# A graph transformer layer: the order of the operations of VectorE, TensorE and ScalarE is changed, and VectorE's unit words are packed

### What does this kernel compute?

```python
x = _layernorm(x + L0(x, edge_index, ...))
# L1, on its input x
q = (x @ Wq + bq).reshape(n, H, C)
k = (x @ Wk + bk).reshape(n, H, C)
v = (x @ Wv + bv).reshape(n, H, C)
e = (edge_attr @ We).reshape(-1, H, C)
k_j = k[src] + e
v_j = v[src] + e
logits = jnp.sum(q[dst] * k_j, axis=-1) / np.sqrt(C)
m = jax.ops.segment_max(logits, dst, num_segments=n)
ex = jnp.exp(logits - m[dst])
denom = jax.ops.segment_sum(ex, dst, num_segments=n)
agg = jax.ops.segment_sum((ex / denom[dst])[..., None] * v_j, dst, num_segments=n)
conv = agg.reshape(n, D) + x @ Wskip + bskip
h = _ln(conv + x, g1, b1)
ffn = jax.nn.gelu(h @ Wf1 + bf1, approximate=False) @ Wf2 + bf2
return _ln(ffn + h, g2, b2)
```

### What does the change do?

In the second layer each engine gets a new order. A step of VectorE was newmax, ke, top, scan, drop, ve, top_low, scaled, low, prod, acc, shifted, logit, wgt, and becomes newmax, scaled, top, scan, drop, ke, top_low, ve, acc, shifted, prod, low, logit, wgt. A step of ScalarE was top_high, last_hot (of unit s+2), high, scale, unit, hot_t, hot_f, exp, and becomes top_high, scale, high, unit, hot_t, exp, hot_f, last_hot (of unit s+3). A step of TensorE was sum, run, top, hot_t, hot (p_y), node, e, last_hot, q, lt, and becomes sum, run, top, hot_t, e, node, hot, last_hot, lt, q. Where an operation waits for several semaphores, their order changes too. In both layers the table that VectorE reads holds one 16-bit word for a unit (the group's number plus one) in place of two 32-bit words; the eight words of eight units are loaded together, and the two values that a unit needs are worked out from its word at that unit. In the second layer this stands between prod and low; in the first, where the load stood. GpSimd writes each group one slot further on in the ring. The diff is cut to its core: of blocks that only moved, the lines with the operation and its last waits.

```diff
@@ -565,8 +562,8 @@
...
-        self.need = [nc.vector.alloc_register(f"{name}_need{i}") for i in range(RING)]
-        self.unit = [nc.vector.alloc_register(f"{name}_unit{i}") for i in range(2 * RING)]
+        self.words = [nc.vector.alloc_register(f"{name}_word{i}") for i in range(RING)]
+        self.need, self.at = (nc.vector.alloc_register(name + n) for n in ("_need", "_at"))
...
-                    out=self.rows[:, slot, t, :], out_offset=None, in_=self.table,
+                    out=self.rows[:, (slot + 1) % RING, t, :], out_offset=None, in_=self.table,
...
-    def load_units(self, dve, first):
-        dve.load(self.unit, self.k.dreg[0:1, bass.ds(first, RING), :].rearrange("a o c -> a (o c)"))
-        for i in range(RING):
-            dve.reg_alu(self.need[i], self.unit[2 * i + 1], 1, ALU.max)
-
-    def slot(self, dve, i):
-        return dve.snap(self.unit[2 * i], min_val=0, max_val=RING - 1)
-
-    def wait_landed(self, dve, i):
-        dve.wait_ge(self.landed, dve.snap(self.need[i], min_val=1, max_val=GROUPS))
+    def advance(self, dve, j, i):
+
+        if i == 0:
+            dve.load(self.words, self.k.need[0:1, bass.ds(j, RING)])
+        dve.reg_alu(self.need, self.words[i], 1, ALU.max)
+        dve.reg_alu(self.at, self.words[i], RING - 1, ALU.bitwise_and)
+
+    def slot(self, dve):
+        return dve.snap(self.at, min_val=0, max_val=RING - 1)
+
+    def wait_landed(self, dve):
+        dve.wait_ge(self.landed, dve.snap(self.need, min_val=1, max_val=GROUPS))
         gate(dve, self.passed)
...
@@ -1125,59 +1123,58 @@
...
-                if has(s, 3, UNITS) and n3 == 0:
-                    gather.load_units(dve, s + 3)
...
                     dve.wait_ge(node_mm, s + 1)
                     nc.vector.tensor_reduce(out=newmax[:, b, :], in_=p_node[:, :, :].rearrange("p t h -> p h t"), op=ALU.max, axis=AX.X).then_inc(newmax_done, 1)
-                if has(s, 3, UNITS):
-                    gather.wait_landed(dve, n3)
-                    dve.wait_ge(e_mm, s + 4)
...
-                    here = gather.rows[:, bass.ds(slot, 1), :, :].rearrange("p o t c -> p (o t) c")
-                    nc.vector.tensor_tensor(ke[:, c, :, :], here[:, :, 0:D], p_e[:, :, :], ALU.add).then_inc(ke_done, 1)
+                if has(s, -1, UNITS):
+                    dve.wait_ge(scale_done, s)
+                    nc.vector.tensor_tensor(scaled[:, :, :], u.acc[:, (p - 2) % RING, :, :],
...
                     nc.vector.scalar_tensor_tensor(out=top[:, b, :], in0=top[:, c, :], scalar=u.unit[:, p, 2:3], in1=newmax[:, b, :],
...
                     dve.wait_ge(lt_mm, s + 2)
-                    dve.wait_ge(blk_in[n], laps(s + 1, n, RING, 32))
                     nc.vector.tensor_tensor_scan(runmax[:, c, :], neg[:, n, :], p_lt, -3.0e38, ALU.add, ALU.max).then_inc(run_done, 1)
...
                     nc.vector.tensor_tensor(drop[:, b, :], top[:, c, :], top[:, b, :], ALU.subtract).then_inc(drop_done, 1)
...
+                    gather.wait_landed(dve)
+                    dve.wait_ge(e_mm, s + 4)
...
+                    nc.vector.tensor_tensor(ke[:, c, :, :], here[:, :, 0:D], p_e[:, :, :], ALU.add).then_inc(ke_done, 1)
...
+                    dve.wait_ge(top_high_done, s + 1)
+                    nc.vector.tensor_tensor(top_low[:, b, :], top[:, b, :], top_high[:, b, :], ALU.subtract).then_inc(top_low_done, 1)
...
                         dve.wait_ge(wgt_done, s)
                     nc.vector.tensor_tensor(ve[:, (p + 3) % 4, :, :, 0:C], here[:, :, D:].rearrange("p t (h c) -> p t h c", h=H),
...
+                if has(s, -1, UNITS):
...
+                    dve.wait_ge(sum_mm, s)
+                    nc.vector.tensor_tensor(u.acc[:, q, :, :], scaled[:, :, :], p_sum.rearrange("p (h c) -> p h c", h=H), ALU.add).then_inc(u.acc_done, 1)
...
-                    dve.wait_ge(top_high_done, s + 1)
-                    nc.vector.tensor_tensor(top_low[:, b, :], top[:, b, :], top_high[:, b, :], ALU.subtract).then_inc(top_low_done, 1)
...
-                    dve.wait_ge(scale_done, s)
-                    nc.vector.tensor_tensor(scaled[:, :, :], u.acc[:, (p - 2) % RING, :, :],
...
-                    dve.wait_ge(high_done, s + 2)
-                    nc.vector.tensor_tensor(low[:, c, :, :], p_run, high[:, c, :, :], ALU.subtract).then_inc(low_done, 1)
+                    dve.wait_ge(top_mm, s + 1)
+                    nc.vector.tensor_tensor(shifted[:, b, :, :], logit[:, p, :, :], p_top, ALU.subtract).then_inc(shifted_done, 1)
...
                     dve.wait_ge(q_mm, s + 3)
                     nc.vector.tensor_tensor(prod[:, :, :].rearrange("p (t h) c -> p t (h c)", t=TILES), ke[:, b, :, :], p_q[:, :, :], ALU.mult).then_inc(prod_done, 1)
-                if has(s, -1, UNITS):
...
-                    dve.wait_ge(scaled_done, s)
...
-                    nc.vector.tensor_tensor(u.acc[:, q, :, :], scaled[:, :, :], p_sum.rearrange("p (h c) -> p h c", h=H), ALU.add).then_inc(u.acc_done, 1)
...
-                    dve.wait_ge(top_mm, s + 1)
-                    nc.vector.tensor_tensor(shifted[:, b, :, :], logit[:, p, :, :], p_top, ALU.subtract).then_inc(shifted_done, 1)
+                if has(s, 4, UNITS):
+                    gather.advance(dve, s + 4, n4)
...
+                    dve.wait_ge(high_done, s + 2)
+                    nc.vector.tensor_tensor(low[:, c, :, :], p_run, high[:, c, :, :], ALU.subtract).then_inc(low_done, 1)
...
                     nc.vector.tensor_reduce(out=logit[:, n2, :, :].rearrange("p t h -> p (t h)"), in_=prod[:, :, :], op=ALU.add, axis=AX.X).then_inc(logit_done, 1)
...
                         wgt[:, p, :, :, :], ve[:, p % 4, :, :, :], p_w.unsqueeze(3).to_broadcast([P, TILES, H, HC]), ALU.mult).then_inc(wgt_done, 1)
...
-            staggered(dve, 3, 1, step)
+            staggered(dve, 4, 1, step)
...
@@ -1194,45 +1191,43 @@
...
                     nc.scalar.copy(top_high[:, b, :], top[:, b, :]).then_inc(top_high_done, 1)
...
-                    act.wait_ge(last_hot_mm, s + 3)
...
-                    nc.scalar.activation(last_hot[:, n2, :, :], p_x[:, :, :], ACT.Relu, bias=one).then_inc(last_hot_done, 1)
...
+                    nc.scalar.activation(scale[:, b, :], drop[:, b, :], ACT.Exp, bias=u.unit[:, p, 2:3]).then_inc(scale_done, 1)
...
                     nc.scalar.copy(high[:, c, :, :], p_run).then_inc(high_done, 1)
...
-                    nc.scalar.activation(scale[:, b, :], drop[:, b, :], ACT.Exp, bias=u.unit[:, p, 2:3]).then_inc(scale_done, 1)
...
                     unit_scalars(nc, act, k, u, s + 4, n4, scale_done)
...
+                    act.wait_ge(hot_t_mm, s + 5)
                     nc.scalar.activation(hot_t[:, n4, :, :], p_x[:, :, :], ACT.Relu, bias=one).then_inc(hot_t_done, 1)
...
-                    nc.scalar.activation(hot_f[:, n3, :, :], p_y[:, :, :], ACT.Relu, bias=one).then_inc(hot_f_done, 1)
...
-                    act.wait_ge(shifted_done, s + 1)
...
+                    act.wait_ge(shifted_done, s + 1)
                     nc.scalar.activation(p_w, shifted[:, b, :, :], ACT.Exp).then_inc(exp_done, 1)
...
+                    nc.scalar.activation(hot_f[:, n3, :, :], p_y[:, :, :], ACT.Relu, bias=one).then_inc(hot_f_done, 1)
...
+                    act.wait_ge(last_hot_mm, s + 4)
+                    nc.scalar.activation(last_hot[:, n3, :, :], p_x[:, :, :], ACT.Relu, bias=one).then_inc(last_hot_done, 1)
...
                 if has(s, -1, UNITS):
...
                     pe.wait_ge(wgt_done, s)
...
                         last = nc.tensor.matmul(p_sum, hot_f[:, q, t, :], wgt[:, q, t, :, :].rearrange("p h c -> p (h c)"),
...
+                    pe.wait_ge(run_done, s + 2)
...
                     nc.tensor.transpose(p_run_flat[:, :], runmax[:, c, :], k.ident[0:TILES * H, 0:TILES * H]).then_inc(run_mm, 1)
...
                     pe.wait_ge(top_low_done, s + 1)
...
                         nc.tensor.matmul(p_top[:, t, :], hot_t[:, p, t, :], top_high[:, b, :], start=True, stop=False)
                         last = nc.tensor.matmul(p_top[:, t, :], hot_t[:, p, t, :], top_low[:, b, :], start=False, stop=True)
...
                     nc.tensor.matmul(p_x[:, :, :].rearrange("p t e -> p (t e)"), node_code[:, n4, 0, :], code[:, n4, :], start=True, stop=True).then_inc(hot_t_mm, 1)
+                    pe.wait_ge(e_in[n4], laps(s + 4, n4, RING, 16))
...
+                        pe.wait_ge(ve_done, s + 4)
...
+                        last = nc.tensor.matmul(p_e[:, 2 * i:2 * i + 2, :].rearrange("p t c -> p (t c)"), attr[:, n4, i, :], k.we[:, :], start=True, stop=True)
...
+                    pe.wait_ge(low_done, s + 2)
+                    nc.tensor.matmul(p_node[:, :, :].rearrange("p t h -> p (t h)"), one_row[:, :], less_far[:, :], start=True, stop=False)
...
+                        nc.tensor.matmul(p_node[:, t, :], last_hot[:, n, t, :], far[:, :], start=False, stop=False)
```

(152 more changed lines are left out.)

25 lines of the change are left out of this document (2 added, 23 removed).

### What did one profiled run look like?

How to read it: one execution, slowest core, us unless ns; L and a number is a source line. 1 busy time by engine, 2 the same in 40 slices (tenths; PEclk the granted TensorE clock), 3 DMA queues, 4 the chain that set the end, 5 groups by cost and what they waited for, 6 DMA issues and landing times. The chain is left out here.

```text
span 9331.4 us, 284636 instructions
## 1 busy us (share of the span) xinstructions
PE 7087.0 (76%) x72060; PEld 5987.6 (64%) x72060; DVE 6474.2 (69%) x22958; ACT 3687.6 (40%) x10913; POOL 6126.2 (66%) x6618
## 2 busy tenths in 40 slices
PE   2666666666677777766788888888888888888866
PEld 2555555555666666652577777777777777777754
DVE  4444444444444444459888888889988888998887
ACT  0322233333333333320345555555555555555544
POOL 2777777777777777762577777767666666666600
PEclk6555555555555555556899999999999999999988
DMA  6333333333333333344555555555555555555522
GB/s 180 82 75 75 75 76 76 76 76 76 76 77 77 77 78 78 78 83 147 154 167 169 168 169 165 163 161 161 158 158 156 156 153 155 153 153 150 149 72 60
DMA packets 1219913, 1116.65 MB, mean 120 GB/s; under 512 B 488326, under 2 KB 1054614, under 8 KB 1219084
## 3 DMA queue, kind: packets, MB, share of 16 engines
q0 software_dynamic: 266640, 701.22, 28.8%
q1 hardware_dynamic: 910334, 399.11, 16.0%
q10 hardware_dynamic: 42878, 15.64, 0.7%
HBM read 924.92 MB, written 190.19 MB: 120 GB/s over the span
## 5 line engine op out<-in xcount | busy, mean ns | idle before, releaser
L591 POOL DMA_INDIRECT e_rows<-kv_table,e_index x3136 | 2991.1, 954 | 1345.0 <-issue 915.3
L591 POOL DMA_INDIRECT g_rows<-table,g_index x3136 | 2977.6, 949 | 960.0 <-issue 918.4
L676 PE MATMUL g_p_sum<-g_wgt,g_hot_f 128*128 128x136 f32 x7040 | 1918.9, 454 | 106.2 <-DVE g_wgt L761 21.3
L676 PEld LDWEIGHTS g_p_sum<-g_wgt,g_hot_f 128*128 128x128 f32 x7040 | 1637.5, 330 | 337.2 <-DVE g_wgt L761 269.5
L649 ACT CAST g_hot_f<-g_hot 128x512 f32<-128x512 bf16 x880 | 543.8, 618 | 2618.9 <-DVE g_hot L640 2616.3
L657 PE MATMUL g_p_hot<-k_ident_b,g_hot 128*128 128x128 bf16 x3520 | 534.8, 307 | 1157.8 <-DVE g_hot L640 1157.0
L657 PEld LDWEIGHTS g_p_hot<-k_ident_b,g_hot 128*128 128x128 bf16 x3520 | 302.9, 131 | 1232.3 <-DVE g_hot L640 1231.4
L736 DVE TENSOR_TENSOR g_score<-g_rows,g_p_tgt 128x32 f32<-128x32 f32 x880 | 164.6, 187 | 1295.9 <-POOLq L80 1032.9
L1300 PE MATMUL e_p_e<-k_we,e_attr 128*128 128x256 f32 x3520 | 1027.1, 416 | 0.4 <-DVE e_ve L1155 0.3
L1252 PE MATMUL e_p_sum<-e_wgt,e_hot_f 128*128 128x136 f32 x7040 | 977.2, 282 | 2.7 <-DVE e_wgt L1186 2.7
L1252 PEld LDWEIGHTS e_p_sum<-e_wgt,e_hot_f 128*128 128x128 f32 x7040 | 896.2, 194 | 3.4 <-DVE e_wgt L1186 3.4
(11 more groups left out here) (204 smaller groups left out, 14516.2 us busy)
## 6 DMA issues: line engine op xcount, KB each, us to landing
e_attr<-in_attr_t SPq DMA_DIRECT2D x880, 128.0 KB
e_qblk<-q_table SPq DMA_DIRECT2D x880, 96.0 KB
agg<-g_acc SPq DMA_DIRECT2D x880, 68.0 KB
agg<-e_acc SPq DMA_DIRECT2D x880, 68.0 KB
g_rows<-table,g_index POOLq DMA_INDIRECT x3136
e_rows<-kv_table,e_index POOLq DMA_INDIRECT x3136
g_cols<-in_dst_cols SPq DMA_DIRECT2D x880, 2.0 KB
g_tblk<-tgt SPq DMA_DIRECT2D x880, 6.0 KB
```

The lines of the kernel that those rows point to most:

```text
L591: nc.gpsimd.indirect_dma_start(out=self.rows[:, slot, t, :], out_offset=None, in_=self.table, in_offset=bass.IndirectOffsetOnAxis(ap=self. ...
L676: last = nc.tensor.matmul(u.p_sum[p % banks][:, :, :].rearrange("p h c -> p (h c)"), u.hot_f[:, p, t, :], u.wgt[:, p, t, :, :].rearrange(" ...
```

### How fast was the old version?

| | before |
|---|---|
| time, median of 3 | 9,334.32 us |
| the profiled execution's own time | 9,333.45 us |
| its span | 9,331.4 us |
| TensorE busy | 7,087.0 us (76%) |
| VectorE busy | 6,474.2 us (69%) |
| GpSimd busy | 6,126.2 us (66%) |
| ScalarE busy | 3,687.6 us (40%) |

### Did it help?

The edit saved 2.3% of the run time.

The kernel after takes 9,120.23 us (9,111.93 to 9,126.24) against 9,336.29 us before (medians of four runs each): a ratio of 0.9768, 95% interval 0.9751 to 0.9785, or 216 us. The profiled span is 9,124.6 us.

A forecast was written before the change was run, and what follows sets the result against it. VectorE's second-layer units, 4.95 us each with 4.46 busy, were taken to set the time. Waits of 219.6 + 45 + 30 = 295 us, less gathers and ring, leave 225 us: 9,110 us, between 9,020 and 9,220.

The forecast's parts named there:

- The wait for the exponential ends: Second layer: VectorE's 219.6 us wait before e_wgt should go, through two long operations ahead of e_wgt and ScalarE's order.
- Most of the scan's wait for its transpose goes: Second layer, before e_runmax: with the transpose ahead of TensorE's q products, 45 of 55.1 us go.
- The register load costs a third less: VectorE's load in the second layer, behind e_prod with fewer words: a third of 91.8 us goes, counted as 30 us.
- The gathers keep 60 to 70 us of the gain: GpSimd's gathers, 5.02 us per group of four, hold units near 4.85 us in the second layer's first third.
- A new ring through e_last_hot and e_top_high eats a little: Second-layer cycle e_top_low, TensorE, e_hot_f, e_last_hot, e_top_high: 4.4 to 4.6 us; at worst 5.1 us, giving 9,465 us.
- The sum: Second layer, 880 units: 219.6 + 45 + 30 = 295 us from three waits; likely gain 225 us after deductions.

### Why the prediction held, and where its parts missed

The main cause of the 216 us is the exponential's place on ScalarE. Before, ScalarE did a 0.68 us conversion of the one-hot matrix (e_hot_f) just ahead of it, and VectorE's weighting (e_wgt) waited for the exponential 219.6 us in all; after, 0.6 us. With that one move in the old kernel the time was 9,055.07 us, against 9,343.79 without it (0.970). That is 289 us, more than the whole change gains, because the 16-bit words take about 98 us of it back (9,120.23 us with them, 9,022.23 with 32-bit words in the same kernel). With all new orders but the exponential behind e_hot_f it was 10,206.18 us; there e_hot_f also waits for products that TensorE's new order makes later.

- **The wait for the exponential ends: right**, but the reason was too wide. The prediction gave two causes: the two long operations that VectorE now has ahead of e_wgt, and ScalarE's order. The old VectorE order with the one ScalarE move lost the wait too, and the new orders of all three engines with the old register loads took 9,048.31 us, 7 us less than the one move, within the uncertainty. So on top of the ScalarE move, new distances between VectorE's operations bring nothing that was measured; whether they would have ended the wait without it was not tried. By the Trainium skill (VectorE: DVE Perf Modes, The DRAIN you can't avoid), a semaphore after every operation of a chain on VectorE costs nothing over one after the last. No run here shows that, as every order keeps a semaphore after each operation.
- **Most of the scan's wait for its transpose goes: right in size, the cause not shown.** 55.1 us became 1.7; 45 were counted. The prediction gave TensorE's order as the cause, with the transpose ahead of the q products. But with the one move on ScalarE and TensorE's old order the wait was already down to 11.2 us.
- **The register load costs a third less: wrong, and this step failed.** The prediction took fewer words and a place behind a 0.68 us operation for a gain of 30 us. VectorE's stand at the load grew from 91.8 us to 153.5, since a load of eight 16-bit words takes 1,908 ns where one of sixteen 32-bit words took 1,183. Moving to 32-bit words alone, at the same place, took the load to 596 ns and the time from 9,120.23 to 9,022.23 us. The 16-bit words in the old orders cost 110 us. In the term of the prediction: 30 us less was forecast and 62 us more were measured.
- **The gathers keep 60 to 70 us of the gain: right mechanism, mis-sized for this kernel.** The price hung on a unit of 4.62 us. The unit came out at 4.70 us because of the load, so there was less to hold back. At the late pace of 1,191 operations in 400 us, the first 1,600 us from 4,700 on would hold 4,764 of VectorE's operations; they held 4,680, that is 6.0 units or 28 us. The kernel before was short by 3.0 units or 15 us there by the same count, so about 13 us of this are new. Where the unit did reach 4.54 us, with 32-bit words, the same sum gives 66 us and VectorE's wait for the gathers was 84.7 us. A gather was also taken as longer than it is: 5.02 us for a group of four, from the first layer, where the second has 658 gathers in 800 us, 4.86 us for a group. And the 60 to 70 us, called a third of the gain, are under a quarter of the 295 us that they are taken from.
- **A new ring through e_last_hot and e_top_high eats a little: not seen.** In the whole second layer of the kernel after VectorE waited 0.3 us for e_top_high.
- **The sum.** Predicted: 295 us from three waits, less 60 to 70 for the gathers and a little for the ring, 225 us. Measured, from VectorE's first e_wgt of the second layer to its last in the two profiled executions: 4,376 us before and 4,172 after, 204 us less. VectorE's busy time fell by 5 us there (3,924.5 to 3,919.1) and its idle time by 199 (451.5 to 252.9). By operation, the idle time just ahead of it fell from 235.6 to 0.2 us for e_wgt, from 91.8 to 0.5 for e_newmax and from 55.1 to 1.1 for the scan, 381 us in all. It rose from 12.1 to 153.5 us for e_low, from 56.7 to 83.9 for e_ke, which needs the gathers, and from 1.3 to 11.8 for e_acc, 179 us in all. So the total came out close by luck in part: the load missed by 92 us to the bad, and about 38 us too much set aside for the gathers, and 25 us more than counted from the other two waits, made up for most of it.

### What carries over to other kernels?

When an engine waits for a short operation of another, look first at what stands ahead of that operation in the other's own order: here swapping two neighbours on ScalarE brought as much as reordering three engines. Read a register load's own duration in the trace before changing its format: 16-bit words made it 3.2 times as long as the same eight words in 32 bits. And when a change bundles two edits, run each alone, since the gain of one here hid a loss of about 98 us in the other.

### What did the runs show of the hardware that was not expected?

- A register load of VectorE costs by its words, and by their width the other way round: 596 ns for eight of 32 bits, 1,149 to 1,200 ns for sixteen of 32 bits, 1,908 ns for eight of 16 bits. By the Trainium skill (Runtime: NRT & Kernel Launch, Instruction fetch mechanics), a bulk load of registers takes about 200 ns for each register. That is said of loads from HBM; these loads read a table in SBUF, on the chip, and took 238 ns for each 16-bit word (1,908 / 8) and 74 ns for each 32-bit word (596 / 8 and 1,183 / 16), so for them the measurement decides.
- A wait can cost an engine more than its idle time. With the exponential moved forward in the old kernel, VectorE's busy time per unit fell from 4.46 to 4.39 us, and e_wgt then starts 0.08 us before e_logit ends. That this overlap is the whole reason is not shown.
- In the new orders with the old register loads nearly all operations of VectorE are longer than in the old order with the one move, by 2 to 15 ns (e_logit 686 against 676 ns, e_scaled 293 against 280). Its busy time per unit is again 4.46 us although it hardly waits. That gives back, with 54 us of busy time in the second layer, the 50 us of idle time that the new orders save. What lengthens the operations was not tried.
- TensorE's granted clock was 0.97 of full speed in the second layer of the kernel before. It was 0.99 to 1.00 in the kernel after, and also with the one move alone, with the new orders alone and with the 32-bit words; full speed is the higher of its two levels (2.4 GHz). It was 0.96 with the 16-bit words in the old orders, where TensorE was busy 84% of the time, and 0.97 with the exponential late, where it was busy 80%; in the kernel before it was busy 88%, in the faster ones 90 to 93%. So the clock went up with the faster kernels, but not strictly with the busy share. Its share of the gain was not separated.
